# Reordering work around the gathers and masks of a masked convolution on one core

### What does this kernel compute?

```python
h = gelu(xn @ fc1_w + fc1_b); x = x + (h @ fc2_w + fc2_b)     # the MLP: fc1, fc2
# second layer, x is (8, 24, 56, 56), 144 hidden channels
mask = (conv1x1(x, w_mask) + b_mask >= 0)
s = sigmoid(mean_hw(x) @ w_sal.T + b_sal)
vector = (s >= 72nd largest of s)                              # about 72 of 144 channels kept per image
h = relu(bn(conv1x1(x, w_pw1))) * maxpool3x3(mask) * vector
h = relu(bn(depthwise3x3(h, w_dw))) * mask * vector
out = x + bn(conv1x1(h, w_pw2)) * mask
```

### Which lines change?

The last `fc2` comes ahead of the first gathers on TensorE. The first mask piece's matmuls and the second quad's saliency matmul move ahead of `pw1`; VectorE compares that piece first. The comparisons of pieces 1 and 2, which were inside block 3's taps, now stand between blocks 2 and 3. The overflow matmul and the flag's copy move up to there, to a spare column of PSUM. ScalarE rectifies block 4 ahead of the copy of the second rest gather. Of the last block, ScalarE rectifies one half and VectorE the other.

```diff
@@ -215,8 +215,8 @@
             "pool_done pool_spread sal_mm sal_biased sal_tanh sal_step vec_ready place_mm")
         place_ready, select_ready, gather_mm, gathered, over_ready, over_mm, flag_ready = sems(
             "place_ready select_ready gather_mm gathered over_ready over_mm flag_ready")
-        diag_ready, pw1_mm, h1_act, edges_zero, taps_mm, h2_act, taps_dve = sems(
-            "diag_ready pw1_mm h1_act edges_zero taps_mm h2_act taps_dve")
+        diag_ready, pw1_mm, h1_act, edges_zero, taps_mm, h2_act, h2_dve, taps_dve = sems(
+            "diag_ready pw1_mm h1_act edges_zero taps_mm h2_act h2_dve taps_dve")
         mask_mm, mask_ready, last_mm, last_taken, out_ready, h3_copied = sems(
             "mask_mm mask_ready last_mm last_taken out_ready h3_copied")
 
@@ -259,7 +259,7 @@
             return len(PE_BLOCKS) * r + PE_BLOCKS.index(b)
 
         def h2_writes(r, b):
-            return 2 * (BLOCKS * r + RELU2_ORDER.index(b) + 1)
+            return (2 * BLOCKS - 1) * r + min(2 * (RELU2_ORDER.index(b) + 1), 2 * BLOCKS - 1)
 
         def dve_taps_up_to(r, b):
             return 4 * len(TAPS) * (len(DVE_BLOCKS) * r + DVE_BLOCKS.index(b) + 1)
@@ -579,11 +579,6 @@
             for s in range(STEPS):
                 for k in range(2 * s + RING, min(2 * s + RING + 2, 2 * STEPS)):
                     fc1(k)
-                if s == STEPS - 1:
-                    pe.wait_ge(place_ready, 2)
-                    gather_w1(0, 0, 7)
-                    pe.wait_ge(gelu_done, 2 * STEPS - 2)
-                    gather_near(0, 4)
                 fc2(s)
                 if s == NW:
                     saliency(0)
@@ -640,7 +635,8 @@
                     if b != PE_BLOCKS[0]:
                         pe.wait_ge(h2_act, h2_writes(r, PE_BLOCKS[PE_BLOCKS.index(b) - 1]))
                     elif r:
-                        pe.wait_ge(h2_act, 2 * BLOCKS * r)
+                        pe.wait_ge(h2_act, h2_writes(r - 1, BLOCKS - 1))
+                        pe.wait_ge(h2_dve, r)
                 for j in ((0, 1, 2, 3), (4, 5, 6, 7, 8))[part]:
                     dy, dx = TAPS[j]
                     for c in range(4):
@@ -681,6 +677,8 @@
 
             def h2_written(r, b):
                 pe.wait_ge(h2_act, h2_writes(r, b))
+                if b == BLOCKS - 1:
+                    pe.wait_ge(h2_dve, r + 1)
 
             def later_mask(r, quad, h, bank):
 
@@ -700,23 +698,28 @@
 
             def overflow():
                 pe.wait_ge(over_ready, 1)
-                nc.tensor.matmul(psum[0:1, 0, 0:1], L("ones"), overs, start=True, stop=True).then_inc(over_mm, 1)
+                nc.tensor.matmul(psum[0:1, 0, BANK - 1:BANK], L("ones"), overs, start=True, stop=True).then_inc(over_mm, 1)
 
             def evacuated(r, n, k):
                 pe.wait_ge(h1_act, h1_writes(r, round_number(n, k)))
 
             def convolve(r):
                 if r == 0:
+                    pe.wait_ge(place_ready, 2)
+                    gather_w1(0, 0, 7)
+                    gather_near(0, 4)
+                    pe.wait_ge(x2_whole, 2)
+                    mask_logits(0, 2)
+                    saliency(1)
                     pe.wait_ge(gathered, copied(0, "near", 0))
                     pw1(0, 0, 0)
+                    pe.wait_ge(mask_ready, 1)
                     pw1(0, 0, 1)
-                    saliency(1)
                     pe.wait_ge(sal_biased, 2)
                     gather_far(0, 4)
                     pw1(0, 0, 2)
                     pw1(0, 0, 3)
                     pe.wait_ge(gathered, copied(0, "far", 0))
-                    mask_logits(0, 4)
                     count_kept(1)
                 else:
                     pe.wait_ge(last_taken, 8 * r)
@@ -735,8 +738,8 @@
                 pw1(r, 1, 0)
                 pw1(r, 1, 1)
                 if r == 0:
-                    pe.wait_ge(mask_ready, 1)
                     pe.wait_ge(place_ready, 4)
+                    pe.wait_ge(gathered, copied(0, "far", 0))
                 taps(r, 0, 0)
                 pw1(r, 1, 2)
                 pw1(r, 1, 3)
@@ -756,12 +759,14 @@
                 pw1(r, 2, 3)
                 if r == 0:
                     evacuated(0, 2, 2)
+                    overflow()
                     mask_logits(1, 0)
                     evacuated(0, 2, 3)
                     mask_logits(2, 2)
                 taps(r, 4, 0)
                 if r == 0:
                     pe.wait_ge(mask_ready, 2)
+                    pe.wait_ge(flag_ready, 1)
                     gather_rest(0, 0)
                 taps(r, 4, 1)
                 if r == 0:
@@ -797,9 +802,6 @@
                     mask_logits(6, 0)
                     pe.wait_ge(mask_ready, 6)
                     mask_logits(7, 2)
-                    pe.wait_ge(mask_ready, 7)
-                    overflow()
-                    pe.wait_ge(flag_ready, 1)
                     pe.wait_ge(mask_ready, 8)
                 else:
                     evacuated(r, 4, 3)
@@ -1020,7 +1022,7 @@
                     act.wait_ge(taps_dve, dve_taps_up_to(r, b))
                 else:
                     act.wait_ge(taps_mm, taps_before(r, b) + 1)
-                for a in range(2):
+                for a in range(1 if b == BLOCKS - 1 else 2):
                     rows = h2[b][:, a::2, :]
                     nc.scalar.activation(rows, rows if b in DVE_BLOCKS else psum[:, 4 + 2 * a:6 + 2 * a, 0:CC], ACT.Relu,
                                          bias=far_col(b, a, BND)).then_inc(h2_act, 1)
@@ -1072,8 +1074,9 @@
                 relu2(r, 2)
                 if r == 0:
                     rest_gathered(0, 0, 0)
+                relu2(r, 4)
+                if r == 0:
                     rest_gathered(0, 1, 2)
-                relu2(r, 4)
                 relu1(r, 3, 0)
                 relu1(r, 3, 1)
                 relu1(r, 3, 2)
@@ -1330,11 +1333,11 @@
                 if r == 0:
                     pool(1)
                     dve.wait_ge(bn_step, 7)
+                    mask_out(0, 2)
                     logits(1)
                     sigmoid(1)
                     own_values(1)
                     choose(1)
-                    mask_out(0, 4)
                     places(1)
                     selections(1)
                     link(nc.vector.tensor_scalar(over, kept, float(CAP), None, ALU.is_gt))
@@ -1342,17 +1345,16 @@
                     dve.wait_ge(borders_zero, 4)
                     dve.wait_ge(gathered, copied(0, "far", 0))
                     taps(0, 2)
-                    taps(0, 3, range(0, 4))
                     mask_out(1, 0)
+                    dve.wait_ge(over_mm, 1)
+                    nc.vector.tensor_copy(flag[:, :], psum[0:1, 0, BANK - 1:BANK]).then_inc(flag_ready, 1)
                     mask_out(2, 2)
-                    taps(0, 3, range(4, len(TAPS)))
+                    taps(0, 3)
                     mask_out(3, 0)
                     mask_out(4, 0)
                     mask_out(5, 2)
                     mask_out(6, 0)
                     mask_out(7, 2)
-                    dve.wait_ge(over_mm, 1)
-                    nc.vector.tensor_copy(flag[:, :], psum[0:1, 0, 0:1]).then_inc(flag_ready, 1)
                 else:
                     dve.wait_ge(last_mm, 4 * r)
                     dve.wait_ge(out_stored, 16 * 2 * B * r)
@@ -1364,6 +1366,9 @@
                     taps(r, 3)
                 output(r, 0, 0, 0)
                 output(r, 0, 1, 0)
+                dve.wait_ge(taps_mm, len(PE_BLOCKS) * (r + 1))
+                nc.vector.tensor_scalar(h2[BLOCKS - 1][:, 1::2, :], psum[:, 6:8, 0:CC], far_col(BLOCKS - 1, 1, BND), 0.0,
+                                        ALU.add, ALU.max).then_inc(h2_dve, 1)
                 output(r, 1, 0, 0)
                 output(r, 1, 1, 4)
 
```

### What did one profiled run look like?

One profiled execution on the slowest core, in us unless ns is written; L12 is line 12 of the kernel. 1 busy time (PEld: TensorE's weight loads), 2 busy tenths in 40 slices (PEclk: granted clock), 3 DMA queues, 4 the chain that ended last, 5 costly groups with the idle time before them and its releaser, 6 DMA issues. The chain is left out here.

```text
span 461.2 us, 16046 instructions
## 1 busy us (share of the span) xinstructions
PE 414.9 (90%) x7134; PEld 253.0 (55%) x7134; DVE 259.8 (56%) x490; ACT 259.0 (56%) x462; POOL 117.8 (26%) x106
## 2 busy tenths in 40 slices
PE   5977999999999999999979989989999697989980
PEld 3434766766777666766645422255685264444540
DVE  0435777777777778877833323634349990003614
ACT  3985667677777777666659978914333403350110
POOL 3203543455454444443410000020008300000000
PEclk9998999999999999999999968965599958999996
DMA  8400000000000000000000000000000000000224
GB/s 340 172 0 1 4 4 1 3 3 1 4 4 3 3 3 2 3 4 3 1 3 1 0 1 0 2 1 1 0 4 4 2 4 1 3 3 3 62 50 108
DMA packets 1511, 9.37 MB, mean 20 GB/s; under 512 B 288, under 2 KB 288, under 8 KB 1184
## 3 DMA queue, kind: packets, MB, share of 16 engines
q1 hardware_dynamic: 1440, 8.32, 5.4%
HBM read 5.91 MB, written 2.41 MB: 18 GB/s over the span
## 5 line engine op out<-in xcount | busy, mean ns | idle before, releaser
L1411 POOL TENSOR_TENSOR arena<-arena 128x588 f32<-128x588 f32 x64 | 75.1, 1174 | 121.2 <-DVE arena L1140 121.1
L649 PE MATMUL psum<-xn_h,dwork 32*32 32x392 f32 x2016 | 65.9, 538 | 3.7 <-ACT arena L1025 2.6
L875 ACT ACTIVATE arena<-arena 128x588 f32<-128x588 f32 x64 | 44.5, 695 | 32.6 <-POOL arena L1411 32.6
L1138 DVE TENSOR_TENSOR arena<-psum,early 128x588 f32<-128x588 f32 x64 | 49.1, 768 | 20.6 <-PE psum L392 19.6
L882 ACT ACTIVATE arena<-psum 98x588 f32<-98x588 f32 x64 | 42.0, 656 | 28.6 <-PE psum L403 28.6
L403 PE MATMUL psum<-early,arena 128*98 128x128 f32 x384 | 55.0, 279 | 2.0 <-ACT arena L882 1.9
L649 PEld LDWEIGHTS psum<-xn_h,dwork 32*32 32x32 f32 x2016 | 39.5, 108 | 24.6 <-issue 14.2
L1140 DVE TENSOR_REDUCE arena<-arena 128x12 f32<-128x588 f32 x64 | 49.0, 766 | 2.2
L392 PE MATMUL psum<-arena 64*49 64x147 f32 x1024 | 46.6, 297 | 2.4 <-DVE arena L1138 2.4
L403 PEld LDWEIGHTS psum<-early,arena 128*98 128x98 f32 x384 | 39.2, 127 | 16.1 <-issue 13.1
L392 PEld LDWEIGHTS psum<-arena 64*49 64x49 f32 x1024 | 28.0, 121 | 22.7 <-issue 17.5
(11 more groups left out here) (133 smaller groups left out, 633.2 us busy)
## 6 DMA issues: line engine op xcount, KB each, us to landing
out<-x SPq DMA_DIRECT2D x16, 147.0 KB
late<-late_in SPq DMA_DIRECT2D x1, 1836.5 KB, 14.1
x<-x_in SPq DMA_DIRECT2D x2, 784.0 KB, 5.6
x<-x_in SPq DMA_DIRECT2D x1, 1568.0 KB, 10.2
early<-early_in SPq DMA_DIRECT2D x1, 538.0 KB, 5.5
early<-early_in SPq DMA_DIRECT2D x1, 256.5 KB, 2.8
```

The source lines that it names most:

```text
L649: mm = nc.tensor.matmul(psum[Q * c:Q * (c + 1), 4 + 2 * (quarter % 2) + quarter // 2, 0:CC], diag[number % 2][rows, Q * j:Q * (j + 1)], h1 ...
L875: nc.scalar.activation(score[p], score[p], ACT.Exp).then_inc(p_ready, 1)
L1138: nc.vector.tensor_tensor(score[p].rearrange("p (b n) -> p b n", b=2), psum[:, 0:2, 0:UC // 2], rel, ALU.add).then_inc(s_biased, 1)
L1411: nc.gpsimd.tensor_tensor(v, v, top, ALU.subtract).then_inc(s_shifted, 1)
```

### What were the times without the change?

| what | value |
|---|---|
| time, median of 3 (lowest to highest) | 464.81 us (463.28 to 466.39) |
| the profiled execution's own time; its span | 463.01 us; 461.2 us |
| TensorE busy | 414.9 us, 90% |
| VectorE busy | 259.8 us, 56% |
| ScalarE busy | 259.0 us, 56% |
| mean granted TensorE clock | 0.929 of full |

### What was expected?

TensorE was taken to set the pace in the second half, so its stalls and their clock cost were summed: 8.2 + 3.9 + 1.4 + 0.6, about 14 us off 464.8, predicting 450.5 us, range 443 to 456.

### Faster or slower?

Change in run time: -3.9%.

The changed kernel takes 446.24 us, median of 4 runs (445.11 to 448.49); the kernel before takes 464.73 us, median of 4 (463.28 to 466.39). The ratio is 0.9607, with a 95% interval of 0.9553 to 0.9661. The profiled execution took 445.11 us, with a span of 443.2 us against 461.2 us, and a mean granted TensorE clock of 0.954 against 0.929. It is the fastest of the four; the others, at a clock of 0.954, 0.949 and 0.939, took 445.21, 447.26 and 448.49 us, so what separates them goes with the clock.

The account below looks back on a forecast made before the run.

Parts of the forecast that it names:

- ten microseconds: Middle: VectorE's block 3 taps ahead of the first later mask comparison, said to make TensorE stand 4.35 us.
- The wait and its clock, 8.2 and 3.9 us: Middle: TensorE's 4.35 and 2.60 us waits go, with the slow clock behind each, saving 8.2 and 3.9 us.
- VectorE's block 3 about 1 us later, with slack: Middle: VectorE finishes block 3 perhaps 1 us later, with more slack than that.
- The start, forecast at 1.4 us: Start: fc2 fills 0.9 us of the 2.25 us selections wait and a later 0.5 us wait vanishes: 1.4 us.
- 0.2 us lost to the overflow matmul: The moved overflow matmul costs 0.2 us elsewhere.
- the slow stretch up to 334 us: Start: clock falls around 303.2 us, before the moved fc2 could begin, so this stretch was left as it is.
- The end, 0.7 us: End: VectorE's half, about 1.03 us, runs beside ScalarE's, whose two halves took 1.72 us in a row; 0.7 us goes.
- the flag, 0.1 us: End: the flag gives 0.1 us.
- the 14 us summed: Whole kernel: 8.2 + 3.9 + 1.4 + 0.6, about 14 us off 464.8.
- the case that the clock does not fall there: Start, favourable side: if the clock does not fall, up to 12 us more go; no separate chance given.
- The way to the other side: Middle: half clock lasts on from 334 us, some 30 us costing 15 us, time 466 us; no separate chance given.

### Why was the prediction right, and where it was not?

Three stretches of TensorE are compared here: the start runs from the end of the 15th `fc2` (the last but one) to the first taps of block 4, the middle from there to the first taps of block 6, the rest from there to the end.

**Main cause.** Some 12 of the 18 us come from two waits of TensorE in the middle of the program and from the slow clock behind each. In the kernel before, VectorE did 8.7 us of a block's taps ahead of a mask comparison that TensorE needed: TensorE stood still for 4.35 us, the granted clock fell in that wait, at 368.0 us, from 1.00 to 0.50 (2.4 to 1.2 GHz), and the work behind ran slowly up to 378 us. Then ScalarE kept TensorE waiting 2.60 us, because a copy that nobody needed yet stood ahead of a rectification, and the 128 taps behind took 4.99 us. With those two orders changed alone, in the kernel before, the time fell from 464.38 to 451.80 us. With the comparisons alone put back into the changed kernel (the flag's copy with them), the wait was 4.36 us again and everything from there on 7.1 us longer. With the copy alone put back, the wait was 2.60 us and the taps behind it took 5.03 instead of 3.66 us, 4.0 us in all.

VectorE in the kernel before: the first four taps of block 3, then the two comparisons, of which the first released TensorE.

```profile
359.82 2.21 DVE L1292 TENSOR_SCALAR arena<-xn_h,dwork 128x392 f32<-128x392 f32 x4
361.94 6.54 DVE L1295 SCALAR_TENSOR_TENSOR arena<-xn_h,dwork,arena 128x392 f32<-128x392 f32 x12
368.39 1.98 DVE L1302 TENSOR_SCALAR x<-psum,small 128x784 f32<-128x784 f32 x2
```

In the changed kernel the first comparison starts at 356.09 us and the gather at 360.89 us, with no wait between. The forecast put the taps ahead of the comparison at ten microseconds; they were these 8.7 us, and no term of its sum hangs on the figure.

The Trainium skill, TensorE: Matmul & The Clock Gate, "What's actually happening", says that the default state is the throttled one and that activity releases it. In the middle the trace agrees: with the comparisons put back, the clock fell at about 364.5 us, TensorE having stood still since 361 us, and came back at about 371 us under steady taps. The start of the kernel before differs: TensorE was busy for 27.38 of the 29 us from 304 to 333 us, and the clock stayed at 0.50 until 333.9 us. There the measurement decides.

**The wait and its clock, 8.2 and 3.9 us.** Forecast from the same matmuls at both clocks: 4.52 against 6.87 us for 160 taps, and so on. The middle stretch shrank by 12.23 us, from 37.72 to 25.49 us, against 12.1 us forecast. This step was right in mechanism and size: the two short gathers there ran at full clock once no wait stood ahead of them.

**VectorE's block 3 about 1 us later, with slack.** Right. Seen from the start of VectorE's two blocks of taps it ended 0.95 us later (41.56 us against 40.61 us), and TensorE never waited for it.

**The start, forecast at 1.4 us with 0.2 us lost to the overflow matmul, was the step that failed.** It gave 4.1 us (58.57 to 54.46 us). The forecast reasoned that the clock falls at 303.2 us before the moved `fc2` can begin, which it did, and that the slow stretch up to 334 us therefore stays, which it did not. A fall at the same moment says nothing about the return. In the changed kernel the clock came back at 313.4 us for 6.8 us, and the far gather took 2.44 instead of 4.51 us, and the two `pw1` groups 1.78 and 1.80 instead of 3.11 and 2.89 us. Together with the saliency matmul (0.69 against 0.85 us) that is 4.65 us, of which later taps at half clock gave some back. The far gather in the kernel before and in the changed one:

```profile
315.55 4.51 PE L560 MATMUL psum<-late,arena 32*128 32x43 f32 x80 [0.47 <-DVE small L1236]
...
314.79 2.44 PE L560 MATMUL psum<-late,arena 32*128 32x43 f32 x80
```

The waits of the stretch fell by 0.4 us only (3.31 to 2.90 us): the moved `fc2` cut the wait for the selections from 2.25 to 0.76 us, and the 0.47 us ahead of the far gather went, but a new wait of 1.55 us came for the choice of channels. The choice waited for ScalarE's tanh, which now stood behind 2.23 us of rectification. The overflow matmul pushed the work behind it by 0.12 us, against 0.2 us forecast.

With the whole start put back into the changed kernel, the stretch took 58.77 us, the clock was at half for 30.7 us as before, and the kernel took 451.26 us against 446.24 us, so these edits do make the difference. Of the eight kernels profiled, in the four with the first mask piece's matmuls and the saliency matmul ahead of `pw1` the clock returned 10.2, 10.2, 13.7 and 13.7 us after its fall, in the four with them late 23.9, 30.7, 30.7 and 30.7 us. Either half of the start's edits does less alone: with `fc2` first and the mask piece late the start took 55.23 us, with the mask piece first and `fc2` late 57.96 us. Which of the moved matmuls, if it is one of them, brings the clock back sooner, and why it returned at 23.9 us in one profile with the mask piece late, stays open: no run took the mask piece and the saliency matmul apart.

**The end, 0.7 us, and the flag, 0.1 us.** ScalarE's 0.91 us and VectorE's 1.03 us ran side by side, and the wait before the last products fell from 1.81 to 1.22 us: 0.6 us. With the two middle edits alone, which leave the end as it was, it was 1.81 us too, and 1.22 us in every kernel with the split. From the last two comparisons' matmuls to the first products after them it was 4.08 us before and 4.03 us after, so the flag gave 0.05 us. It only moved the release of that wait from the flag to the last comparison.

**Not forecast, and not explained: about 1 us.** The first taps of block 6 took 3.65 instead of 4.28 us, at full clock in both. They took 4.23 us with the middle edits alone, 4.44 us with the mask piece late, and 3.65 or 3.66 us in the other four. A gap of 0.45 us inside block 8's taps was gone too, worth 0.3 us. No run isolates either.

The total, 18.0 us of span, was above the 14 us summed. Some 2.9 us of that is the start, whose clock was left out of the sum; a gain from it was counted only for the case that the clock does not fall there, and it did fall. About 1 us is the unexplained part. The way to the other side, more slow clock in the middle, did not come: there was none from 331 us to the last matmul.

### What carries over to other kernels?

Price a wait of the engine that sets the pace together with the clock behind it: here 4.4 us of wait cost 7.1 to 8.2 us, and 2.6 us cost 4.0 us, both read off the same matmuls at the two clocks. Look for work on a helper engine that stands ahead of what the pacing engine waits for and isn't needed yet; moving it back cost nothing here, as long as the helper had slack. And where a slow stretch begins before an edit can act, ask what will end it: the order of the work inside it decides that too.

### What did the runs show of the hardware?

GpSimd's build of block 6's diagonal weights took 0.67 us before, with VectorE idle (the second row below, from the kernel before). In the changed kernel it falls into VectorE's tap operations, which have two operands in SBUF, and took 8.14 us (the first row):

```profile
370.15 8.14 POOL L1482 TENSOR_TENSOR dwork<-late,dwork 128x288 f32<-128x288 f32 x1 [13.38 <-ACT dwork L994]
...
382.57 0.67 POOL L1477 TENSOR_TENSOR dwork<-late,dwork 128x288 f32<-128x288 f32 x1 [21.50 <-ACT dwork L992]
```

VectorE in the changed kernel:

```profile
360.47 17.29 DVE L1298 SCALAR_TENSOR_TENSOR arena<-xn_h,dwork,arena 128x392 f32<-128x392 f32 x32
```

VectorE's 32 operations ended at 377.76 us, and GpSimd's one at 378.29 us, so it seems to have waited for all of them that were left rather than slip in between. An earlier build shows the same in both kernels: it was begun under block 2's taps, took 12.9 us, and ended 0.5 us behind the last of them. The Trainium skill, SBUF — State Buffer, "Who interferes with whom", says that a VectorE instruction with two SBUF inputs contends with a GpSimd instruction that reads SBUF. The trace agrees. The weights are needed at 382.79 us, so it costs nothing here, but the spare time is 4.5 us.

A slow stretch needs no wait. In three of the eight profiles, those of the changed kernel with the copy, the mask piece or `fc2` alone put back, the clock fell at 343.3 to 346.1 us, inside the 5 us in which the second quad's three gathers run back to back, and the 128 taps behind them took 4.98 to 5.02 us instead of 3.66 us. In the five others, the changed kernel among them, the same gathers ran at full clock throughout. With the mask piece late, TensorE in order of time:

```profile
341.25 2.64 PE L560 MATMUL psum<-late,arena 32*128 32x43 f32 x80
343.82 4.99 PE L645 MATMUL psum<-xn_h,dwork 32*32 32x392 f32 x128
```

Such stretches come and go between kernels whose edits lie elsewhere. Whether they also make the spread of 3.4 us among the changed kernel's own four runs is not shown; only the mean clock of each is known, 0.954 in the fastest and 0.939 in the slowest.
